# A gated convolution: the first pair's conv straight from its 18 rows, two row sums on another engine, and the maximum of W in an earlier place

## The diff under test

- Pair 0: the conv takes nine taps directly on the 18 normalised rows. ACT makes the float16 high part `x0h` for each half of the channels, DVE the low part `x0l`; the middle tap row's weights are kept as `wd1h`, `wd1l`. There are 108 matmuls instead of 72 and the two of the row mixing; the channel products of pair 0 read `x0h` and `x0l`.
- Pair 1: windows 0 and 1 are made by DVE, 2 and 3 by GpSimd, whose low parts go in pieces tied to the first steps.
- DVE makes the low parts of `w_c1`, `w_c2`, `w_d2` and of the two combined taps; GpSimd no longer does.
- W's maximum, its matmul and the scale stand ahead of the first gate, and W's splitting begins one step earlier.
- The warming matmuls no longer wait for the Newton steps. GpSimd's row sums that run during the first three pairs come 2, 3 and 2 steps later, and the root of the next image is taken inside them.

```diff
+LATE = (2, 3, 2)
@@ GpSimd
+            taps_scaled(0)
+            taps_scaled(3)
+            weights_scaled(g[:, 1], wscale[:, 0:1]).then_inc(wd_scaled, 1)
             pool.wait_ge(wd_scaled, 1)
             taps_low(0)
-            taps_low(3).then_inc(wd_low, 1)
...
+            taps_low(3)
+            nc.gpsimd.tensor_tensor(wd1, g[:, 1], wd1_high, ALU.subtract).then_inc(wd_low, 1)
...
             root(0)
...
+            pool.wait_ge(xtl_done, WIN + 2)
+            for c in (2, 3):
+                row_window(nc.gpsimd, 1, c, WHOLE).then_inc(xt_done, 1)
+            for c in (2, 3):
                 pool.wait_ge(xt_done, WIN + c + 1)
                 pool.wait_ge(xth_done, WIN + c + 1)
+                for n, part in enumerate(PARTS):
+                    pool.wait_ge(lo_done, FIRST_PIECES_AT + 2 * (c - 2) + n - 1 + LO0)
+                    ins = row_window_low(nc.gpsimd, 1, c, part)
+                ins.then_inc(xtl_done, 1)
@@ ScalarE
-            for c in range(WIN):
-                rows_high(0, 0, c)
-            x_high(0, 0, 0)
-            x_high(0, 0, 1)
-
-            keep_m12(0)
+            for h in range(H):
+                act.wait_ge(xn_halves, h + 1)
+                nc.scalar.activation(x0h[:, :, :, h], xn[:, :, 0:BR + 1, h], ACT.Copy).then_inc(xth_done, WIN // H)
             rows_high(1, 1, 0)
+            rows_high(1, 1, 1)
+
+            act.wait_ge(wd_low, 2)
             hidden_d(0)
             hidden_c(0)
-            rows_high(1, 1, 1)
             tap_bias(0)
+            rows_high(1, 1, 2)
+            rows_high(1, 1, 3)
@@ VectorE
-            window(0)
-            window(1)
-            window_low(0)
-            window_low(1)
-            window(2)
-            dve.wait_ge(xtl_done, 1)
-            window(3)
-            window_low(2)
-            window_low(3)
+            for h in range(H):
+                dve.wait_ge(xn_halves, h + 1)
+                dve.wait_ge(xth_done, WIN // H * (h + 1))
+                nc.vector.tensor_tensor(x0l[:, :, :, h], xn[:, :, 0:BR + 1, h], x0h[:, :, :, h],
+                                        ALU.subtract).then_inc(xtl_done, WIN // H)
+            dve.sem_inc(xn_done, 1)
+            taps_low(2).then_inc(wd_low, 1)
             normalise(0, 1, 1)
-            x_low(0, 0, 0)
-            x_low(0, 0, 1)
-            m12_rest(0)
+
+            dve.wait_ge(xn_done, 2)
+            for c in (0, 1):
+                row_window(nc.vector, 1, c, WHOLE).then_inc(xt_done, 1)
+            for c in (0, 1):
+                dve.wait_ge(xt_done, WIN + c + 1)
+                dve.wait_ge(xth_done, WIN + c + 1)
+                row_window_low(nc.vector, 1, c, WHOLE).then_inc(xtl_done, 1)
+            weight_max(4)
             yd_rest(0)
+            weight_diagonal(diag_w, 4).then_inc(wmax_done, 1)
             yc_rest(0)
-            weight_max(4)
-            weight_diagonal(diag_w, 4).then_inc(wmax_done, 1)
-            dve.wait_ge(norm_loaded, 3 * 16)
+            for part in range(4):
+                split_taps(0, 0, part)
+            dve.wait_ge(wred_done, 2)
+            weight_scale(4, 1)
+            dve.wait_ge(wscale_done, 2)
@@ TensorE
+            def conv_rows():
+                wd1 = [w.rearrange("p (h k m) -> p h k m", h=H, k=3) for w in (wd1h, wd1l)]
+                for h in range(H):
+                    for j, k in [(j, k) for k in range(TAPS) for j in (0, 2)] + [(1, k) for k in range(TAPS)]:
...
+                        for half in range(2):
...
+                            ky = (k // 3 + half) % 3
+                            w = (wdh, wdh, wdl)[j][:, WIN - 1 if ky == 2 else 0, h] if ky != 1 else wd1[j // 2][:, h]
+                            r = half + ky
+                            ins = nc.tensor.matmul(
+                                yp[M * half:M * half + M, 0, :], w[:, k % 3],
+                                (x0h, x0l, x0h)[j][:, r % 2, r // 2:r // 2 + BR, h, k % 3:k % 3 + COLS],
+                                start=(h == 0 and j == 0 and k == 0), stop=(h == H - 1 and j == 1 and k == TAPS - 1))
+                ins.then_inc(rows_summed, 1)
...
             pe.wait_ge(wd_high, 1)
-            pe.wait_ge(gnewton, 4)
...
             pe.wait_ge(wd_low, 1)
-            conv_slots(0, 0, 0, len(slots) // 2)
-            pe.wait_ge(wd_low, 2)
-            conv_slots(0, 0, len(slots) // 2, len(slots) // 2)
-
+            conv_rows()
+
+            pe.wait_ge(wmax_done, 2)
+            nc.tensor.matmul(acc[:, 0, 0:P], ones, diag_w, start=True, stop=True).then_inc(wred_done, 1)
             pe.wait_ge(c_loaded, 2 * 16)
             pe.wait_ge(w2_low, 1)
-            row_sums(0)
             channel_slots(0, 0)
             channel_slots(0, 1)
             tap_products(0)
...
                 if g == 1:
-                    pe.wait_ge(wmax_done, 2)
-                    nc.tensor.matmul(yp[:, 1, 0:P], ones, diag_w, start=True, stop=True).then_inc(wred_done, 1)
                     pe.wait_ge(dsb_done, 1)
+                    pe.wait_ge(wd_low, 2)
```

More of the change, by code:

```diff
@@ L57 @@
 WARM = 16
+FIRST_PIECES_AT = 1
+LATE = (2, 3, 2)
 DRAIN_AT = 2
@@ L208, in build, with rows_part @@
         wcomb = [g[:, 0], tap_rows(spare2[:, nR:2 * nR]), tap_rows(spare2[:, 2 * nR:3 * nR]), g[:, 2]]
+        ROWS0 = 2 * (BR + 1) * ROW
+        def rows_part(a):
+            return a[:, 0].rearrange("p w r h c -> p (w r h c)")[:, 0:ROWS0].rearrange(
+                "p (a r h c) -> p a r h c", a=2, h=H, c=SC)
+        x0h, x0l = rows_part(xth), rows_part(xtl)
+        wd1h = wh[:, TAPS - 1].rearrange("p h m -> p (h m)")[:, 0:nR]
+        wd1l = wl[:, TAPS - 1].rearrange("p h m -> p (h m)")[:, 0:nR]
         W_TAPS = 5
@@ L253, in build @@
         gnewton = sem("gnewton")
+        xn_halves = sem("xn_halves")
         xn_done = sem("xn_done")
@@ L288, in build @@
         U0, HI0, LO0, USED0, DR0, ST0 = 2, 2, 2, 4, 4, 16
+        ROOT_GATE = 2 * STEPS + ROOT_AT
         LAST_IN_YP = 2 * PAIRS * B - 2
@@ L408, in taps_low @@
                 return nc.gpsimd.tensor_tensor(wd_window(wdl, c), wcomb[c], wd_window(wdh, c), ALU.subtract)
+            wd1 = wd1l.rearrange("p (h k) -> p h k", h=H)
+            wd1_high = wd1h.rearrange("p (h k) -> p h k", h=H)
+            pool.wait_ge(combined, 2)
             pool.wait_ge(wscale_done, 1)
@@ L441, in x_low_quarter, with split_rows @@
                     ins.then_inc(xcl_done, 1)
-            def split_rows(p, q, g, x_low_of=None):
+            def split_rows(p, q, g, x_low_of=None, root_of=None):
                 pool.wait_ge(xn_done, p + 1)
@@ L454, in at_gate @@
                             steps[0] += 1
+                    if root_of is not None and g + steps[0] == IMG * (root_of - 1) + ROOT_GATE:
+                        root(root_of)
                     pool.wait_ge(lo_done, g + steps[0] - 1 + LO0)
@@ L480, in split_rows @@
                     low_part(c)
+                if root_of is not None and g + steps[0] <= IMG * (root_of - 1) + ROOT_GATE:
+                    root(root_of)
             root(0)
[L483 to L497, removed]
+            pool.wait_ge(xtl_done, WIN + 2)
+            for c in (2, 3):
+                row_window(nc.gpsimd, 1, c, WHOLE).then_inc(xt_done, 1)
@@ L510, in _ @@
-            second_low(3)
+                for n, part in enumerate(PARTS):
+                    pool.wait_ge(lo_done, FIRST_PIECES_AT + 2 * (c - 2) + n - 1 + LO0)
+                    ins = row_window_low(nc.gpsimd, 1, c, part)
+                ins.then_inc(xtl_done, 1)
             def ahead(i, q):
                 g = IMG * i + STEPS * q
+                late = LATE[q] if PAIRS * i + q < len(LATE) else 0
                 if q == 1 and i < B - 1:
-                    split_rows(PAIRS * i + q + 2, (q + 2) % PAIRS, g + ROWS_STATS_AT, PAIRS * i + q + 1)
+                    split_rows(PAIRS * i + q + 2, (q + 2) % PAIRS, g + ROWS_STATS_AT + late, PAIRS * i + q + 1,
+                               i + 1)
@@ L517, in ahead @@
                 else:
-                    split_rows(PAIRS * i + q + 2, (q + 2) % PAIRS, g + ROWS_AT)
+                    split_rows(PAIRS * i + q + 2, (q + 2) % PAIRS, g + ROWS_AT + late)
             for i in range(B - 1):
@@ L522, in _ @@
                 ahead(i, 1)
-                root(i + 1)
                 ahead(i, 2)
@@ L531, in _ @@
         def _(act):
+            act.sem_inc(xch_done, 2)
+            act.sem_inc(m12_high, 1)
             act.dma_start(vec[:], vecs).then_inc(norm_loaded, 16)
@@ L593, in _ @@
             act.wait_ge(w_loaded[0], 16)
+            nc.scalar.activation(wd1h.rearrange("p (h k) -> p h k", h=H), g[:, 1], ACT.Copy, scale=wscale[:, 0:1])
             taps_high((0, 3))
@@ L624, in step @@
                     high(g - 1, (l - 1) % IMG)
-                if p == 0 and e == 1:
+                if p == 0 and e == 0:
                     act.wait_ge(wscale_done, 2)
                     act.wait_ge(w_loaded[2], 2 * 16)
[L628 to L631, removed]
```

(77 more changed lines are left out.)

## The computation

```python
xg = group_norm(x, 32 groups)                     # x: 8 x 256 x 64 x 64, float32
yc = relu(w_c1 @ xg + b_c1)                       # 1x1, 256 -> 64 channels
c  = w_c2 @ yc + b_c2                             # 64 -> 256
yd = relu(conv3x3(xg, w_d1) + b_d1)               # 256 -> 64
d  = w_d2 @ yd + b_d2                             # 64 -> 9 taps
attn = 1 + tanh(d[:, None] + c[:, :, None])       # channel x tap x position
out = x + einsum('bnkhw,onk->bohw', patches3x3(xg) * attn, W)
```

## Where the time went without the edit

| | |
|---|---|
| time, median of 3 runs | 2106.9 us (2106.86 to 2107.58) |
| profiled execution | 2105.9 us, span 2104.1 us |
| PE busy | 2049.2 us (97%) |
| DVE busy | 1863.6 us (89%) |
| ACT busy | 1588.2 us (75%) |
| POOL busy | 735.4 us (35%) |
| PE busy and granted clock, 30 to 40 us | 6.91 us, 0.83 |
| 40 to 50 us | 6.11 us, 1.00 |
| 50 to 60 us | 3.46 us, 0.55 |
| 60 to 70 us | 6.56 us, 0.60 |
| 70 to 80 us | 7.63 us, 0.91 |
| 80 to 90 us | 8.65 us, 0.92 |
| 90 to 100 us | 10.00 us, 1.00 |

### Profiler output for the unedited kernel

How to read it: one execution, slowest core, us unless ns; L and a number is a source line. 1 busy time by engine, 2 the same in 40 slices (tenths; PEclk the granted TensorE clock), 3 DMA queues, 4 the chain that set the end, 5 groups by cost and what they waited for, 6 DMA issues and landing times.

```text
span 2104.1 us, 44720 instructions
## 1 busy us (share of the span) xinstructions
PE 2049.2 (97%) x18212; PEld 874.5 (42%) x18212; DVE 1863.6 (89%) x1918; ACT 1588.2 (75%) x2130; POOL 735.4 (35%) x551
## 2 busy tenths in 40 slices
PE   3799999999999999999999999999999999999999
PEld 1344444444444444444444444444444444444444
DVE  7999888998899888998889988899888998888887
ACT  3777878777777778777777777877777777777776
POOL 4543333433333333433334333343333334333200
PEclk9899999999999999999999999999999999999999
DMA  4131012110031110311112111130111301111101
GB/s 156 30 121 32 20 46 110 57 46 26 26 125 42 47 46 7 125 41 46 46 46 86 46 41 46 46 108 25 45 43 46 126 12 40 41 46 46 46 6 61
DMA packets 33035, 115.82 MB, mean 55 GB/s; under 512 B 3008, under 2 KB 3648, under 8 KB 32576
## 3 DMA queue, kind: packets, MB, share of 16 engines
q1 hardware_dynamic: 32400, 112.83, 15.3%
q10 hardware_dynamic: 432, 0.14, 0.0%
HBM read 71.01 MB, written 33.55 MB: 50 GB/s over the span
## 4 chain that ended last, share of the span: by engine, by line
PE 81%; DVE 14%; issue 2%; ACT 2%; POOL 0%; DMA 0%; SPq 0%; DVEq 0%; ACTq 0%; POOLq 0%
PE acc L1050 56%; PE yp L1069 12%; PE sc L1003 5%; DVE u L834 5%; DVE ul L842 4%; PE yp L1090 2%; PE sc L999 2%; ACT t L550 2%; DVE dhi L819 2%; PE yp L1050 1%; PE yp L1101 1%; DVE dsb L815 0%; PE yp L1080 0%; DVE bnst L733 0%; PE acc L1022 0%
## 5 line engine op out<-in xcount | busy, mean ns | idle before, releaser
L550 ACT ACTIVATE t<-sc,vec 128x512 f32<-128x512 f32 x1152 | 713.9, 659 | 446.3 <-PE sc L1003 280.7
L834 DVE SCALAR_TENSOR_TENSOR u<-t,xn 128x1024 f32<-128x1024 f32 x576 | 703.1, 1221 | 203.2 <-ACT t L550 202.2
L1050 PE MATMUL acc<-uh,wh 64*128 64x512 f16 (+1 forms) x4504 | 861.1, 377 | 0.2 <-DVE osb L854 0.2
L1050 PE MATMUL acc<-uh,wl 64*128 64x512 f16 (+1 forms) x4504 | 855.0, 374 | 0.0
L1050 PE MATMUL acc<-ul,wh 64*128 64x512 f16 (+1 forms) x4504 | 855.0, 374 | 0.0
L842 DVE TENSOR_TENSOR ul<-u,uh 128x1024 f16<-128x1024 f32 x576 | 713.8, 1239 | 7.8 <-ACT uh L557 7.8
L557 ACT ACTIVATE uh<-u 128x1024 f16<-128x1024 f32 x576 | 609.4, 1058 | 0.4 <-DVE u L834 0.4
L365 POOL TENSOR_TENSOR xt<-xn 128x528 f32<-128x528 f32 (+1 forms) x244 | 329.6, 1351 | 676.2 <-DVE ul L842 481.7
L370 POOL TENSOR_TENSOR xtl<-xt,xth 128x528 f16<-128x528 f32 (+1 forms) x244 | 353.2, 1447 | 493.6 <-DVE ul L842 478.2
L1050 PEld LDWEIGHTS acc<-uh,wh 64*128 64x128 f16 x4504 | 222.7, 94 | 383.8 <-PE acc L1050 143.1
L1050 PEld LDWEIGHTS acc<-uh,wl 64*128 64x128 f16 x4504 | 224.0, 94 | 257.8 <-issue 0.6
(11 more groups left out here) (124 smaller groups left out, 975.7 us busy)
## 6 DMA issues: line engine op xcount, KB each, us to landing
xraw<-in_x_dram SPq DMA_DIRECT2D x32, 1024.0 KB, 8.8
osb<-in_x_dram SPq DMA_DIRECT2D x32, 1024.0 KB, 5.0
out_dram<-osb SPq DMA_DIRECT2D x31, 1024.0 KB, 4.0
yc<-yc SPq DMA_DIRECT2D x64, 128.0 KB, 2.3
wstage<-in_w_out_dram SPq DMA_DIRECT2D x1, 1280.0 KB, 14.9
osb<-in_w_out_dram SPq DMA_DIRECT2D x1, 1024.0 KB, 16.9
out_dram<-osb SPq DMA_DIRECT2D x2, 512.0 KB, 2.8
uh<-in_w_d_dram SPq DMA_DIRECT2D x1, 576.0 KB, 3.9
```

The source lines that it names most:

```text
L550: nc.scalar.activation(t[:, :, h, :], sc[:, h, :].rearrange("p (r c) -> p r c", c=COLS), ACT.Tanh, bias=vec[:, 2 + h:3 + h]).then_inc(t_do ...
L834: nc.vector.scalar_tensor_tensor(out=u[:, l % 2].rearrange("p (r c) -> p r c", c=COLS), in0=t[:].rearrange("p r h c -> p (r h) c"), scalar ...
L1050: ins = nc.tensor.matmul(sum_of(n)[:, m, :].rearrange("p (r c) -> p r c", c=COLS)[:, rows], w[part, k, h, m * P:(m + 1) * P], v[part, l % ...
```

## Expected

PE was taken to limit the kernel from about 90 us on, a start-up chain before that. 9 us at the first gate plus 1 us behind it: 2106.9 - 10 = 2097 us, 8 times in 10 between 2091 and 2102.

## Measured

Change in run time: -0.4%.

| | before | after |
|---|---|---|
| time, median | 2106.88 us (2106.57 to 2107.58, 6 runs) | 2098.45 us (2097.31 to 2099.58, 6 runs) |
| profiled execution, span | 2105.9 us, 2104.1 us | 2099.09 us, 2097.3 us |
| PE busy | 2049.2 us | 2051.6 us |

The ratio of the runs is 0.996, with a 95% interval of 0.9948 to 0.9972: faster by 0.4%. What follows goes by gates (the start of `u` on DVE, one in each step, counted from 0), which can be set against each other one by one.

A forecast was written before the change was run, and what follows sets the result against it.

The forecast's parts named there:

- the start-up chain: Ahead of about 90 us, a chain over several engines was said to set the first gate, at 63.03 us before.
- a gain at the first gate would reach the end: Whatever the first gate gains, the kernel's end gains, as long as the steps behind it keep their pace.
- The conv was put at 27.6 to 40.0 us: Pair 0's direct conv on PE: start at 27.6 us, end at 40.0 us, 6 us earlier than before.
- Normalising began 1.5 us earlier: Ahead of the conv: Newton steps some 1.5 us earlier, since GpSimd is free by then.
- 54 pairs at 0.23 us: Length of pair 0's direct conv on PE: 54 pairs of matmuls at 0.23 us each.
- The matmul for W's maximum was put at 44 us: On PE ahead of the channel products: held by DVE's sums and reductions to about 44 us, PE idling 4 us.
- from there to the first scores 7 us were counted: Channel products, ReLU, tap products, bias and splitting take 7 us, so first scores at 51 us instead of 56.18.
- the gate would no longer be held behind tanh: First gate on DVE: no longer held by reduction and two 2.4 us operations; starts at 54 us, not 63.03.
- 1 us more was counted for the steps behind the first gate: Steps after the first gate: no wait for the diagonal's matmul and two row sums fewer, 1 us gained.
- 9 us at the first gate: First gate on DVE: start at 54 us instead of 63.03 us, 9 us earlier.
- The slower case: First pairs starved over 10 us by later GpSimd row sums or idle, slow-clocked PE: about 2112 us; slower chance 0.04.

## Afterwards

### Why the prediction was right, and which of its terms was mis-sized

The main cause of the measured 8.4 us is that pair 0's conv reads the normalised rows directly. From the start of normalising to the start of the conv 7.07 us passed before (27.54 to 34.61 us), with row sums and their low parts in between, and 2.47 us after (26.08 to 28.55 us); that is 4.6 of the 6.1 us by which the conv starts earlier, and the other 1.5 us are the earlier normalising. A kernel with the direct conv, but with W's maximum in its old place, all sums of pair 1 on GpSimd and no delay of the later sums took 2096.7 us, beside 2106.0 us for the kernel before and 2099.3 us for the whole change on the same chip. So those three parts together brought nothing. That kernel kept smaller parts of the change too, among them the earlier warming, the low parts of the small weights on DVE and low parts of pair 1 in pieces. No run takes these away alone, and what each is worth stays open.

In what follows gate n is the start of DVE's multiplication in step n, and the first gate is gate 0. Where a kernel with one part altered is compared with the changed kernel, both are counted from the first matmul of the statistics: they reach it up to 0.5 us apart, before the altered part acts.

Point by point:

- It was said that the start-up chain, and not PE's busy time, would decide, and that a gain at the first gate would reach the end. Right: PE's busy total went from 2049.2 to 2051.6 us while the time fell. When the matmul for W's maximum was put behind the channel and tap products, the first gate came 4.1 us earlier and the last gate of the kernel 4.1 us earlier (the median 3.4 us).
- The conv was put at 27.6 to 40.0 us; it ran from 28.55 to 40.81 us. Normalising began 1.5 us earlier (26.08 against 27.54 us), as was counted, with the statistics' last step 1.0 us earlier. 54 pairs at 0.23 us was right, and the conv began 1 us later than forecast; the warming matmuls now end 0.45 us ahead of the conv, which so began at the full clock, while before it stood 3.09 us behind them and its first pairs were 0.43 us apart.
- The matmul for W's maximum was put at 44 us behind an idle of 4 us; it stood at 44.26 us behind 3.45 us.
- The step that was mis-sized came next: from there to the first scores 7 us were counted and 9.0 us passed (44.26 to 53.27 us). After 3.45 us of idling PE ran its six pairs of channel products at half the clock (granted 0.52), 0.43 us apart instead of 0.23 (1.2 us). ACT put the bias of the tap products behind both copies of the hidden channels (0.6 us behind the end of the tap products), and one cast of the splitting met a low part of GpSimd's and took 1.29 instead of 0.42 us. So the first gate stood at 56.54 us and not at 54. The Trainium skill (TensorE: Matmul & The Clock Gate, section "Wait — 56ns, not 53.3ns?") gives a start-to-start of 426.7 ns at 1.2 GHz and 215.7 ns at 2.4 GHz for a matmul of 512 columns; the trace agrees with 0.43 us here and shows 0.22 to 0.23 us for a pair at the full clock.
- That the gate would no longer be held behind tanh was right: 3.71 us before, 0.13 us after. The reason lay less in the maximum's new place than was said. With the maximum put back into its old place the gate was not held either, because its two small operations took 0.16 and 0.29 us: GpSimd's sums, beside which they took 2.42 and 2.40 us in the kernel before, were over by then.
- 1 us more was counted for the steps behind the first gate. They gave 0.7 us by gate 89 and 0.3 us by the last, but as the rest of two larger terms that were not in the sum: 3.2 us won up to gate 9 and 2.6 us lost from there to gate 89. Both come in the main from the delay of GpSimd's later sums. It keeps them off DVE's splitting of W: without the delay two parts of it took 1.79 instead of 0.74 us and 2.1 of the 3.2 us were gone. And it puts two copies of 1.03 us on ACT just where it has the bias and the hidden rows, so that gates 12 and 13 wait 0.63 and 1.32 us: without the delay nothing was lost from gate 9 to gate 89. No delay was 1.1 us better at the end.
- In the sum, 9 us at the first gate and 1 us behind it stood for what was 6.5 and 0.3 us in the two profiled executions. That the medians lie 8.4 us apart, nearer to the 10 us of the forecast than those 6.8 us, is in part luck: the profiled execution of the kernel before was 1.0 us below its median and that of the changed one 0.6 us above.
- The slower case, GpSimd's delayed sums or an idle PE starving the first pairs by over 10 us, named two costs that are real but small: about 1 us net for the delay, and 4.1 us for all that the idle PE brought with it.

Taking W's maximum ahead of the first gate was counted as what frees that gate, with an idle PE as its price. It was a net cost of 2.0 us at the last gate (1.2 us by the medians): with it put back the first gate stood at 52.93 us instead of 56.54 us, 3.2 us earlier from the common start, and the kernel took 2097.2 us. With only its matmul put behind the channel and tap products, everything else of the change kept, the kernel took 2095.1 us, the fastest of all. What differs in the steady part (up to 0.6 us between gate 89 and the last) was not traced.

### What to carry to other kernels

In a start-up chain, a matmul that serves later work must not stand in TensorE's order ahead of one whose inputs are ready: here its wait of 3.45 us was paid in full, and again in the clock of what followed. Count a tiny VectorE operation with the GpSimd instruction that it may meet, not with its own length; the two reductions here kept theirs beside GpSimd's sums. When several things are changed together, follow the lead from step to step: a gain at the first step, a larger one ten steps on and a loss at the thirteenth can each have a cause of its own. Compare two traces from the last instruction that the change cannot have moved: here that point alone differed by up to 0.8 us between executions.

### What the runs showed that was not expected

- A VectorE maximum of two columns (128x1) took 0.16 us alone and 2.13 to 2.42 us beside a GpSimd sum or subtraction; two reductions beside such sums took 2.81 and 2.27 us, as they did without.
- TensorE came back at half the clock (granted 0.50 to 0.52) after 3.09 us of idling (before, ahead of the conv) and 3.45 us (after, ahead of the channel products), and at the full clock (granted 1.00) after 1.57 us (before, ahead of the row mixing) and 1.98 us (with the maximum's matmul behind).
- 50% more conv matmuls (108 for 72) cost 12.3 us where the smaller number took 9.5 us (34.61 to 44.1 us): they ran at the full clock from the first one, where the smaller number ran its first 2.6 us at a granted clock of 0.50.
